# A new order of each engine's work within a stretch

**Profile.** The page is one execution under the profiler, slowest core; times in us unless marked ns, Lnnn a source line. Parts: engine busy times, 40 slices in busy tenths (PEclk is TensorE's granted clock), DMA queues, the critical chain, the costliest instruction groups (busy, mean ns, idle before and its releaser), DMA issues.

```text
span 466.6 us, 8828 instructions
## 1 busy us (share of the span) xinstructions
PE 360.1 (77%) x3629; PEld 263.4 (56%) x3633; DVE 282.8 (61%) x629; ACT 184.1 (39%) x325; POOL 188.6 (40%) x211
## 2 busy tenths in 40 slices
PE   4956866778879989898889988788776795588273
PEld 3833553556768767786768667665344444355221
DVE  0335475786567746757467756727875677746632
ACT  3001422217483456546473456634331343224112
POOL 9034243537262624455361614205451347212314
PEclk9855678579998999899978999998956796669658
DMA  4993240404040310000000000000000000000000
GB/s 117 266 375 90 85 116 1 116 0 117 1 116 4 81 35 1 1 3 1 1 1 3 1 3 1 0 1 2 2 22 1 0 2 22 2 1 0 24 1 22
DMA packets 26364, 19.15 MB, mean 41 GB/s; under 512 B 1910, under 2 KB 24276, under 8 KB 26324
## 3 DMA queue, kind: packets, MB, share of 16 engines
q1 hardware_dynamic: 26163, 18.56, 13.5%
q0 software_dynamic: 160, 0.02, 0.2%
HBM read 17.53 MB, written 1.05 MB: 40 GB/s over the span
## 4 chain that ended last, share of the span: by engine, by line
PE 45%; DVE 28%; ACT 8%; issue 8%; POOL 7%; SPq 2%; DMA 1%; POOLq 0%; DVEq 0%; ACTq 0%
PE PB L740 7%; DVE SC L1100 6%; PE SP L721 6%; PE HBK L822 6%; PE EBK L834 5%; PE HBK L842 3%; PE HBK L884 3%; DVE f_xn L1052 3%; DVE mx L1102 3%; DVE rc L1108 3%; PE SP L702 2%; PE EBK L884 2%; PE PB L746 2%; ACT PT L497 2%; POOL f_rs L308 2%
## 5 line engine op out<-in xcount | busy, mean ns | idle before, releaser
L351 POOL TENSOR_TENSOR SC<-SC,mx 128x1232 f32<-128x1232 f32 x32 | 71.9, 2247 | 129.8 <-DVE mx L1102 129.8
L721 PE MATMUL SP<-ident,SC 128*128 128x128 f32 x320 | 55.6, 318 | 26.4 <-DVE SC L1100 22.1
L497 ACT COPY PT<-SP 128x512 f32<-128x512 f32 (+1 forms) x96 | 46.6, 520 | 64.3 <-PE SP L721 64.3
L721 PEld LDWEIGHTS SP<-ident,SC 128*128 128x128 f32 x320 | 44.6, 168 | 34.8 <-issue 28.7
L489 ACT ACTIVATE SC<-SC 128x1232 f32<-128x1232 f32 x32 | 39.5, 1235 | 44.3 <-POOL SC L351 44.3
L702 PE MATMUL SP<-KB,qT 32*128 32x308 f32 x256 | 33.1, 558 | 18.1 <-ACT PT L497 15.1
L1102 DVE TENSOR_REDUCE mx<-SC 128x16 f32<-128x1232 f32 x32 | 46.0, 1436 | 1.1
L1108 DVE RECIPROCAL rc<-PB 128x128 f32<-128x128 f32 x32 | 30.5, 953 | 21.4 <-PE PB L740 21.1
L822 PE MATMUL HBK<-ein,wi_s 128*128 128x128 f32 x256 | 39.0, 300 | 0.0
L822 PEld LDWEIGHTS HBK<-ein,wi_s 128*128 128x128 f32 x256 | 34.6, 207 | 7.4 <-issue 5.3
L395 POOL TENSOR_TENSOR shared<-Dm,r_p 128x512 f32<-128x512 bf16 x16 | 20.1, 1267 | 39.4 <-DVE Dm L1170 37.0
(11 more groups left out here) (175 smaller groups left out, 628.5 us busy)
## 6 DMA issues: line engine op xcount, KB each, us to landing
BI<-in_fside_Bx16xSxS SPq DMA_DIRECT2D x8, 1232.0 KB, 6.3
wi_s<-in_L_ffn_wi SPq DMA_DIRECT2D x1, 2048.0 KB, 9.3
X<-in_x SPq DMA_DIRECT2D x4, 256.0 KB, 3.8
out<-acc SPq DMA_DIRECT2D x4, 256.0 KB, 2.1
MI<-in_mask_BxSxS_ik SPq DMA_DIRECT2D x8, 77.0 KB, 6.6
ew_s<-in_L_ffn_expert_w SPq DMA_DIRECT2D x1, 512.0 KB, 4.9
ctxn<-in_ctx SPq DMA_DIRECT2D x1, 154.0 KB
am<-in_fside_SxS SPq DMA_DIRECT2D x1, 154.0 KB, 2.7
```

The costliest lines, as they stand in the source:

```text
L351: g.tensor_tensor(S4, S4, m4, ALU.subtract).then_inc(s["shifted"], 1)
L497: sc.copy(PT[:, c0:c1, :].rearrange("p c t -> p (c t)"), SP[:, n, 0:(c1 - c0) * P]).then_inc(s["PTs"], 1)
L721: last = te.transpose(SP[:, n, (c - c0) * P:(c - c0 + 1) * P], SC[i % 2][:, c * P:(c + 1) * P], ident[:])
```

**Starting point.**

- median of the runs: 467.46 us
- the profiled execution's own time: 468.34 us
- its span: 466.6 us
- mean granted TensorE clock: 0.836
- TensorE (PE) busy: 360.1 us, 77%
- VectorE (DVE) busy: 282.8 us, 61%
- ScalarE (ACT) busy: 184.1 us, 39%
- GpSimd (POOL) busy: 188.6 us, 40%
- chain that ended last: PE 45%, DVE 28%, ACT 8%, issue 8%, POOL 7%

**Reference program.**

```python
def _L0_xattn_ref(query, key, value, attention_bias, mask, ...):   # 16 heads of 8
    scores = jnp.einsum('bhid,bhjd->bhij', q, k) / math.sqrt(D_K) + attention_bias
    scores = jnp.where(mask[:, None, :, :] == 0, jnp.float32(-1000000000.0), scores)
    x = jnp.einsum('bhij,bhjd->bhid', jax.nn.softmax(scores, axis=-1), v)
    return x.transpose(0, 2, 1, 3).reshape(...) @ Wo.T + bo
def _L0_ffn_ref(x, w_router, wi, wo):          # 8 experts, 2 chosen, 64 slots, groups of 256 rows
    dispatch, combine = _routing(xg, w_router)
    expert_in = jnp.einsum('gth,gtec->gech', xg, dispatch)
    h = jax.nn.gelu(jnp.einsum('gech,ehf->gecf', expert_in, wi))
    expert_out = jnp.einsum('gecf,efh->gech', h, wo)
    return jnp.einsum('gech,gtec->gth', expert_out, combine)
def _L1_ffn_ref(inputs, gate_w, gate_b, expert_w, expert_b):       # 8 true and 2 null experts
    weights, selected = jax.lax.top_k(softmax(x @ gate_w.T + gate_b), 2)
    ...                                        # null experts dropped, weights normed to 1
    expert_out = jnp.einsum('td,edh->teh', x, expert_w) + expert_b
    return jnp.einsum('te,teh->th', combine_w, expert_out)
```

**Change tried.** The list of every compute engine's stretch is written out three times, for no mixture, the first and the second, and each has an order of its own. The calls are the same. The wait for m_route, which stood in the stretch, is now in `down`. The diff is cut to the new side of ScalarE's and TensorE's lists for the two mixtures (the old lists are in the listing above), with the indentation reduced. Of the others the calls that move are named behind it.

```diff
@@ scalar: stretch
...
+    elif lm == 0:
         copy_ein(m, 0)
         copy_ein(m, 1)
+        if F_:
+            copy_PT(f, 2, 0)
+            copy_PT(f, 2, 1)
         copy_CT(m, 0)
+        if F_:
+            softmax_exp(f, 3)
         copy_CT(m, 1)
+        if F_:
+            copy_PT(f, 3, 0)
+        if A:
+            a_xTcopy(a)
         copy_CT(m, 2)
         copy_CT(m, 3)
+        if F_:
+            copy_PT(f, 3, 1)
         gelu(m, 0)
         gelu(m, 1)
         gelu(m, 2)
+        gelu(m, 3)
+        gelu(m, 4)
         copy_eo(m, 0)
+        if F_:
+            f_xTcopy(f)
+        gelu(m, 5)
+        if A:
+            softmax_exp(a, 0)
+        if lf == 1:
+            route_exp("n_route", ROUTE1, 3, "n_exp", NG, f - B)
+        if lf == 0:
+            route_exp("m_route", ROUTE0, 2, "m_exp", NE, f)
         copy_eo(m, 1)
+        if A:
+            softmax_exp(a, 1)
+            copy_PT(a, 0, 0)
+            copy_PT(a, 0, 1)
         gelu(m, 6)
         copy_eo(m, 2)
         gelu(m, 7)
+        if A:
+            copy_PT(a, 1, 0)
         copy_eo(m, 3)
+        if A:
+            copy_PT(a, 1, 1)
+            softmax_exp(a, 2)
+        if lf == 1:
+            copy_cwT(f)
+    else:
+        if F_:
+            copy_PT(f, 2, 0)
+            copy_PT(f, 2, 1)
+        scale_experts(m, 0)
+        if F_:
+            softmax_exp(f, 3)
+        if A:
+            a_xTcopy(a)
+        scale_experts(m, 1)
+        if F_:
+            copy_PT(f, 3, 0)
+            copy_PT(f, 3, 1)
+        scale_experts(m, 2)
+        if F_:
+            f_xTcopy(f)
+        if A:
+            softmax_exp(a, 0)
+        if F_:
+            route_exp("n_route", ROUTE1, 3, "n_exp", NG, f - B)
+        scale_experts(m, 3)
+        if A:
+            copy_PT(a, 0, 0)
+            softmax_exp(a, 1)
+            copy_PT(a, 0, 1)
+            copy_PT(a, 1, 0)
+            copy_PT(a, 1, 1)
+        if F_:
+            copy_cwT(f)
+        if A:
+            softmax_exp(a, 2)
...
@@ tensor: down
     pe.wait_ge(s["m_hs"], NE * f + 2 * k + 2)
     if k > 0:
         pe.wait_ge(s["m_eos"], NE // 2 * f + k)
+    if k == NE // 2 - 1 and f < B - 1:
+
+        pe.wait_ge(s["m_route"], ROUTE0 * (f + 1) + 17)
     for g in range(2):
         for c in range(FC):
             for q in range(2):
@@ tensor: stretch
...
+    elif lm == 0:
+        if F_:
+            attn_scores(f, 3, lf)
         dispatch(m, 0)
+        if F_:
+            project(f, 1, lf)
         dispatch(m, 1)
+        if F_:
+            turn(f, 2, 0)
+            turn(f, 2, 1)
         turn_C(m, 0)
+        turn_C(m, 1)
+        if F_:
+            weigh_values(f, 2)
+        turn_C(m, 2)
+        if F_:
+            turn(f, 3, 0)
+        if A:
+            a_xTr(a)
+        if F_:
+            turn(f, 3, 1)
+        turn_C(m, 3)
+        if F_:
+            project(f, 2, lf)
+        if A:
+            query(a, la)
+        up(m, 0)
+        if F_:
+            weigh_values(f, 3)
+        if A:
+            attn_scores(a, 0, la)
+        up(m, 1)
+        up(m, 2)
+        if A:
+            attn_scores(a, 1, la)
+        if F_:
+            project(f, 3, lf)
+        up(m, 3)
+        down(m, 0)
+        up(m, 4)
+        if F_:
+            f_xTr(f)
+        up(m, 5)
+        if lf == 0:
+            logits0(f)
+        if lf == 1:
+            logits1(f)
+        up(m, 6)
+        down(m, 1)
+        if A:
+            turn(a, 0, 0)
+            turn(a, 0, 1)
+        down(m, 2)
+        if A:
+            attn_scores(a, 2, la)
+            weigh_values(a, 0)
+        up(m, 7)
+        if lf == 0:
+            positions(f)
+        if A:
+            turn(a, 1, 0)
+        down(m, 3)
+        if A:
+            turn(a, 1, 1)
+            project(a, 0, la)
+        combine(m, 0)
+        if A:
+            weigh_values(a, 1)
+        combine(m, 1)
+        if lf == 1:
+            expert_bias(f)
+    else:
+        if F_:
+            attn_scores(f, 3, lf)
         experts(m, 0)
+        if F_:
+            turn(f, 2, 0)
+            turn(f, 2, 1)
+            project(f, 1, lf)
+            weigh_values(f, 2)
         experts(m, 1)
+        if A:
+            a_xTr(a)
+        if F_:
+            turn(f, 3, 0)
+        if A:
+            query(a, la)
+        if F_:
+            turn(f, 3, 1)
+            project(f, 2, lf)
         experts(m, 2)
+        if A:
+            attn_scores(a, 0, la)
+        if F_:
+            weigh_values(f, 3)
+        if A:
+            attn_scores(a, 1, la)
+        if F_:
+            project(f, 3, lf)
         experts(m, 3)
+        if F_:
+            f_xTr(f)
+            logits1(f)
+        if A:
+            turn(a, 0, 0)
+            turn(a, 0, 1)
+            attn_scores(a, 2, la)
+            weigh_values(a, 0)
+            turn(a, 1, 0)
+            turn(a, 1, 1)
+            project(a, 0, la)
+            weigh_values(a, 1)
+        if F_:
+            expert_bias(f)
...
```

More of the change, by code:

```diff
@@ L400, in stretch @@
                 A, F_ = la is not None, lf is not None
[L401 to L407, removed]
+                if lm is None:
+                    if A:
+                        a_rstd(a)
+                    if F_:
+                        shift(f, 3)
+                    if la == 0:
+                        mask_out(a, 0)
+                        block_keys(a, 0, "k_kb")
+                    if F_:
+                        f_rstd(f)
+                    if A:
+                        shift(a, 0)
+                        shift(a, 1)
+                    if la == 0:
+                        mask_out(a, 1)
+                    if lf == 0:
+                        split_x(f)
+                    if A:
+                        residual_bias(a, la)
+                        shift(a, 2)
+                    if lf == 0:
+                        block_keys(f, 1, "k_kb1")
+                        combine_weights(f, 0)
+                        combine_weights(f, 1)
+                elif lm == 0:
+                    if A:
+                        a_rstd(a)
+                    if la == 0:
+                        block_keys(a, 0, "k_kb")
+                        mask_out(a, 0)
+                    if la == 1:
+                        mask_attn(a)
+                    if F_:
+                        shift(f, 3)
@@ new lines, in stretch @@
+                    if A:
+                        shift(a, 0)
+                    if F_:
+                        f_rstd(f)
+                    if A:
+                        shift(a, 1)
+                        residual_bias(a, la)
+                        shift(a, 2)
+                    if lf == 0:
+                        combine_weights(f, 0)
+                        block_keys(f, 1, "k_kb1")
+                        split_x(f)
+                        combine_weights(f, 1)
+                else:
+                    if A:
+                        a_rstd(a)
+                    if la == 1:
+                        mask_attn(a)
+                    if F_:
+                        shift(f, 3)
+                    sum_experts(m, 0)
+                    sum_experts(m, 1)
+                    sum_experts(m, 2)
+                    if A:
+                        shift(a, 0)
+                    if F_:
+                        f_rstd(f)
+                    if A:
+                        shift(a, 1)
+                    sum_experts(m, 3)
+                    if A:
+                        residual_bias(a, la)
+                        shift(a, 2)
@@ L942, in stretch @@
[L942 to L975, removed]
@@ new lines, in stretch @@
+                    if A:
+                        turn(a, 1, 1)
+                        project(a, 0, la)
+                    combine(m, 0)
+                    if A:
+                        weigh_values(a, 1)
+                    combine(m, 1)
+                    if lf == 1:
+                        expert_bias(f)
+                else:
+                    if F_:
+                        attn_scores(f, 3, lf)
+                    experts(m, 0)
+                    if F_:
+                        turn(f, 2, 0)
+                        turn(f, 2, 1)
+                        project(f, 1, lf)
+                        weigh_values(f, 2)
+                    experts(m, 1)
+                    if A:
+                        a_xTr(a)
+                    if F_:
+                        turn(f, 3, 0)
+                    if A:
+                        query(a, la)
+                    if F_:
+                        turn(f, 3, 1)
+                        project(f, 2, lf)
+                    experts(m, 2)
+                    if A:
+                        attn_scores(a, 0, la)
+                    if F_:
+                        weigh_values(f, 3)
+                    if A:
+                        attn_scores(a, 1, la)
+                    if F_:
+                        project(f, 3, lf)
+                    experts(m, 3)
+                    if F_:
```

(131 more changed lines are left out.)

192 lines of the change are left out of this document (39 added, 153 removed).

**Predicted.** TensorE, busy 48.2 of 55 us, bounded first-mixture stretches; a chain through the engines bounded the second. 467.5 less 7.4 (second mixture) less 4 (first) is 456.1, shaded to 457.5 us for new waits; range 441 to 471.

**Effect.** Faster: a run takes 9.7% less time than it did.

The kernel after takes 425.97 us (median of 11 runs, 418.19 to 427.41) against 467.08 us before (10 runs, 462.6 to 470.8). That is 41 us less. The executions of a kernel come in two states, and the ratio over those in the faster state is 0.903, with a 95% interval of 0.897 to 0.909, or 9.7% faster; over the medians of all runs it is 0.912. The forecast was 457.5 us.

A forecast was written before the change was run, and what follows sets the result against it.

The forecast's parts named there:

- the failed step: Four first-mixture stretches: order recovers only some of TensorE's 6.8 us idle; 1 us gained per stretch, 4 us in all.
- The two regimes: First mixture: TensorE busy 48.2 of 55 us; second: 27.4 of 40 us, a chain through engines where order is worth more.
- spared table loads: First mixture, ScalarE: loads fall from six to four a stretch, 1.28 us each; most of the 2.6 us hidden.
- The feared loss: First mixture: block 0's copies behind block 1's Exp idle TensorE 5 us in each of four stretches, 476 us; slower 0.15.
- the stretch without run a: Second-mixture stretch lacking run a: about 1 us gained.
- The gate's place: Second mixture, TensorE: gate's matmuls go ahead of block 0's turn, ending VectorE's 2.16 us idle; 2.2 us per full stretch.
- The last turn's credit: Second mixture: last chunk's turn (0.63 us) and copy (0.37 us) now precede the projection; 1 us per full stretch.

**Why the prediction was wrong.**

The direction was right and the size was not: 457.5 us were forecast, 426 measured. The main cause of the measured gain is that the new order brings run f's last attention block forward in the four first-mixture stretches (run f is the item whose attention a stretch finishes and whose routing it does, run a the one whose attention it begins). The end of such a stretch hangs on it in series: weighed values, projection, norm, gate, routing, run a's third softmax block on VectorE, and then TensorE's last contraction and combine. From VectorE's step that releases this contraction to the end of the stretch it was 7.5 us in the old kernel and 8.3 us in the new one, in each of the three stretches that have the step; that step came 38.3 us into the second such stretch and not 44.6. With this block alone moved forward in the old kernel, the four stretches went from 210.4 to 196.9 us; with only its projection moved back by 3 us in the new kernel, they went from 184.7 to 201.2 us. So the block alone is half of the 25.8 us gained there.

- **First mixture, the failed step.** The prediction said that TensorE is busy 48.2 of 55 us, so that "an order can give back only some of the 6.8 us in which it stands idle", and took 1 us a stretch. The four stretches gained 25.8 us, 6.4 each. Two things were wrong. First, the busy time was treated as fixed work. It held half-speed stretches of TensorE: for the same matmuls it fell from 184.3 to 173.5 us (10.8 us), as the granted clock went from 0.90 to 1.00 in single stretches up to 1.00 in all four. Second, the idle time was put down as hardly to be recovered; it fell from 26.1 to 11.1 us (15.0 us). With run f's last block alone moved forward in the old kernel it fell to 18.1 us, and the busy time to 178.8. In the old kernel this block's values reached VectorE 19.9 us into a stretch and its projection was added to X at 23.6; in the new one that is 14.6 and 20.2.
- **The two regimes.** The prediction held that the order is worth more with the second mixture, where TensorE was busy 27.4 of 40 us. The two full stretches there gained 5.6 and 6.6 us, the four of the first mixture 6.4 each: no such difference. The 4.1 us gained in the two stretches with no mixture were not in the sum at all.
- **What was forecast for ScalarE.** The forecast that most of the two spared table loads a stretch is hidden was right: with two loads put back in each first-mixture stretch, ScalarE worked 2.8 us longer there and the four stretches together took 1.2 us more. The Trainium skill, "ScalarE: Activation LUTs", section "What ACT_TABLE_LOAD costs", gives about 1283 ns for a load and 2.66 us with the drain. The trace agrees with the first (1.28 us each); of the drain no run here shows anything.
- **The feared loss.** The copies of turned probabilities behind the Exp did not hold TensorE up in the first mixture: none of its waits of over 0.6 us there is for them. In the old kernel its two waits of 1.5 us a stretch for such copies looked like the loss, and that was misleading too: with the copies put first there, the waits fell to 0.6 us, new ones of 0.7 and 1.1 us on VectorE appeared, and the four stretches took 216.5 us, not less.
- **Second mixture.** The prediction credited the gate's matmuls ahead of run a's first turn with 2.2 us in each full stretch, the last turn ahead of a projection with 1 us, and the stretch without run a with 1 us, 7.4 us in all; 15.7 came. The gate's place was run by itself: put back behind the turn, it cost the kernel 0.6 us by the medians; in the profiled execution the two full stretches took 7.1 us more, where 4.4 had been credited, and the one without run a 1.5 us less. Of the 7.1 us, 6.7 were TensorE's busy time, the same matmuls at a lower clock, and not VectorE's wait for the gate (2.2 us) that the prediction counted. So this credit is neither confirmed nor refuted in its size. The last turn's credit was not run by itself.
- **GpSimd was left out of the sum.** With its old list alone put back in the new kernel, 15.1 us came back, 7.6 of them in the first mixture and 5.5 in the second. This is the cost of the old list among the new ones, not a share that can be added to the others: the lists fit each other. In the second first-mixture stretch the trace shows where it goes: beside GpSimd's residual sum the norm took 2.36 us and not 1.12, and beside its bf16 split of x the routing took 6.20 us and not 4.67; the step that releases the last contraction, and the end of the stretch, came 1.8 us later. With the residual sum and the key product alone put back, the norm rose from 403 to 577 ns an operation, the routing was not slower, and the whole kernel lost 1.2 us. So the split beside the routing is the likelier part; it was not moved by itself, and its cost is argued from the trace. In the old kernel the routing took 4.70 us, with the split beside it but a shorter wait inside it, so this too is a cost of the old list among the new ones.

Of the first mixture's 25.8 us, the block alone gave 13.5. The other 12.3 us need it together with other moves, of GpSimd's list and of the gate on TensorE among them, and no run divides them.

**What to carry to other kernels.**

When several pieces of work are interleaved, find the serial chain whose end releases the next round and issue its calls ahead of all filler on every in-order engine; a short call on it (here 0.2 us of TensorE) can cost many times its length when it queues behind filler. Do not take a busy share near 90% as a floor: part of it can be the same work at half clock, so a wait costs once as idle time and again in the matmuls behind it. Move the whole chain, not one call: the projection alone gave 5.0 us, the block with its copies and values 13.5 us. And look for a fixed distance between one event and the end of a round: what lies behind it cannot be the gain.

**What the runs showed of the hardware.**

TensorE's granted clock fell to its lower level (1.2 GHz of 2.4) behind short waits, also where it had been busy over 90% of the stretch: behind the 2.03 us of idle time an expansion of eight matmuls took 1.91 us in place of 0.89, and in the kernel with that late projection, longer busy time was 9.1 of the 16.5 us lost. In the kernel after, where the longest idle time in the four stretches is 1.26 us, their clock stayed at 1.00. But the length of one wait does not decide it here. In the second first-mixture stretch of the kernel before, a wait of 1.50 us was followed by an expansion of 1.05 us and a second one of 1.51 us by one of 1.88 us; with the block early the same second wait was followed by one of 1.05 us; and with the copies first a wait of 1.12 us was followed by a contraction of 3.68 us in place of 1.97. These are the two waits of the kernel before, each with the expansion behind it:

```profile
171.03 0.80 PE L702 MATMUL SP<-KB,qT 32*128 32x308 f32 x8 [1.50 <-ACT PT L497]
172.30 1.05 PE L822 MATMUL HBK<-ein,wi_s 128*128 128x128 f32 x8
...
190.02 1.11 PE L702 MATMUL SP<-KB,qT 32*128 32x308 f32 x8 [1.51 <-ACT PT L497]
192.06 1.88 PE L822 MATMUL HBK<-ein,wi_s 128*128 128x128 f32 x8
```

An operation of VectorE's norm (128x128, f32) took 343 ns in the median after, but one of them, in the second stretch with no mixture, took 2268 ns where a GpSimd subtraction of 2.28 us ran at the same time. The Trainium skill, "SBUF — State Buffer", section "Who interferes with whom", says that the two engines share a port pair as an exclusive lock, and that of two operations that need it the one that comes second blocks. The trace agrees: with GpSimd's 1.27 us sum and its 0.7 us key product put back beside it the norm rose from 403 to 577 ns in the mean, and yet the kernel lost 1.2 us, since most of it was taken up by waits that VectorE had anyway.
